# Two-layer post-norm block on eight cores: weight sums one place later, down weights requested behind the transposed tiles, and all silu-up multiplications on VectorE

**Profiler page.** How to read it: one execution, slowest core, us unless ns; L and a number is a source line. 1 busy time by engine, 2 the same in 40 slices (tenths; PEclk the granted TensorE clock), 3 DMA queues, 4 the chain that set the end, 5 groups by cost and what they waited for, 6 DMA issues and landing times.

```text
span 1045.7 us, 17157 instructions; the slowest of 8 cores (1037.7 to 1045.7 us)
## 1 busy us (share of the span) xinstructions
PE 975.6 (93%) x5167; PEld 467.5 (45%) x5167; DVE 563.7 (54%) x991; ACT 470.8 (45%) x787; POOL 233.8 (22%) x238
## 2 busy tenths in 40 slices
PE   8999999999999999979876888999999999999997
PEld 4655444454545454434332333444444444444443
DVE  3243847656566565634845455554586555553333
ACT  3577555656455555423523344443324544443211
POOL 3124502233023330010112233333000333322000
PEclk9999999999999999989997999999999999999999
DMA  9999766444534447466793666645663544420121
GB/s 171 156 127 204 132 126 134 125 103 120 94 105 104 109 100 167 112 120 132 162 192 88 113 121 121 121 81 101 176 197 101 111 81 81 79 44 1 68 84 71
DMA packets 124695, 121.20 MB, mean 116 GB/s; under 512 B 83904, under 2 KB 100416, under 8 KB 121536
## 3 DMA queue, kind: packets, MB, share of 16 engines
q0 software_dynamic: 21648, 50.88, 29.2%
q1 hardware_dynamic: 102816, 69.04, 26.6%
q10 hardware_dynamic: 144, 0.20, 0.1%
HBM read 120.63 MB, written 25.17 MB: 139 GB/s over the span
## 4 chain that ended last, share of the span: by engine, by line
PE 62%; DMA 20%; DVE 6%; issue 4%; SPq 3%; POOL 2%; ACT 2%; DVEq 0%; ACTq 0%; POOLq 0%
PE pb L865 16%; DMA arena<-wgu 15%; PE pb L727 8%; PE pb L794 7%; PE pb L734 4%; PE pb L760 4%; PE pb L674 3%; PE pb L569 3%; PE pb L584 3%; SPq L1682 2%; PE pb L741 2%; PE pb L717 2%; PE pb L499 2%; POOL arena L1648 2%; DMA arena<-xT 2%
## 5 line engine op out<-in xcount | busy, mean ns | idle before, releaser
L794 PE MATMUL pb<-arena 128*128 128x512 f16 x1344 | 296.4, 381 | 37.9 <-DVE arena L1353 23.3
L794 PEld LDWEIGHTS pb<-arena 128*128 128x128 f16 x1344 | 130.6, 98 | 202.4 <-issue 50.1
L865 PE MATMUL pb<-arena 128*128 128x512 f16 (+2 forms) x792 | 166.8, 373 | 0.0
L1648 POOL TENSOR_TENSOR arena<-arena 128x512 f16<-128x512 f16 x72 | 86.2, 1199 | 274.1 <-ACT arena L1085 255.6
L727 PE MATMUL pb<-arena 128*128 128x512 bf16 x512 | 120.8, 379 | 2.4 <-ACT arena L931 2.4
L1624 POOL TENSOR_TENSOR arena<-arena 128x512 f32<-128x512 f32 (+3 forms) x81 | 89.2, 1101 | 150.7 <-ACT arena L996 147.7
L865 PEld LDWEIGHTS pb<-arena 128*128 128x128 f16 x792 | 76.6, 98 | 89.6
L1147 DVE BATCH_NORM_STATS2 st<-arena 128x6 f32<-128x512 f32 x160 | 102.9, 685 | 10.3 <-DVE arena L1268 2.9
L1085 ACT ACTIVATE arena<-arena 128x512 f16<-128x512 f32 x72 | 45.4, 630 | 120.5 <-DVE arena L1353 120.5
L996 ACT ACTIVATE arena<-pb 128x512 bf16<-128x512 f32 (+2 forms) x144 | 78.4, 558 | 30.0 <-PE pb L569 18.2
L914 ACT ACTIVATE rs<-mv,epsc 128x2 f32<-128x2 f32 (+3 forms) x49 | 14.4, 294 | 144.4 <-DVE mv L1379 67.9
(11 more groups left out here) (168 smaller groups left out, 1179.5 us busy)
## 6 DMA issues: line engine op xcount, KB each, us to landing
arena<-wgu POOLq DMA_DIRECT2D x24, 1024.0 KB, 8.5
arena<-x SPq DMA_DIRECT2D x7, 2048.0 KB, 10.7
x2d<-arena SPq DMA_DIRECT2D x32, 256.0 KB, 2.6
y<-arena SPq DMA_DIRECT2D x15, 512.0 KB, 3.0
arena<-xT POOLq DMA_DIRECT2D x6, 1024.0 KB, 25.9
arena<-wdT POOLq DMA_DIRECT2D x12, 512.0 KB, 11.1
od<-arena SPq DMA_DIRECT2D x32, 128.0 KB, 1.8
arena<-od SPq DMA_DIRECT2D x16, 256.0 KB, 5.4
```

The source lines that it names most:

```text
L794: mm = t.matmul(pb[bank][:], w[:, m, ch, :], x[:, ch, :], start=(first and ch == 0), stop=(ch == 3), skip_group_check=not first)
L865: mm = t.matmul(pb[bank][:, 0:hi - lo], hs[h][:, 128 * j:128 * (j + 1)], wd_blk[h // 8][:, h % 8, lo:hi], start=(h == 0), stop=(h == NH - 1))
L1648: g.tensor_tensor(hv, hv, u, OP.mult).then_inc(done, 1)
```

**Old kernel.**

| what | value |
|---|---|
| median of the runs | 1046.72 us |
| the profiled execution: its time / span of its slowest core (core 5) | 1047.05 / 1045.7 us |
| spans of the 8 cores | 1037.7 to 1045.7 us |
| PE / DVE / ACT / POOL busy | 93% / 54% / 45% / 22% |
| DVE busy in 654 to 667 us (about one place) | 7.29 of 13 us |
| GpSimd's multiplications (L1648), 72 of 128x512 f16 | 86.2 us, 1199 ns each |
| VectorE's additions from PSUM in `corner` (L1353), 128x512 f32 | 680 ns each |
| first phase's places / second phase's places | about 558 to 714 us / about 800 to 953 us |

**Computes.**

```python
x = layernorm(x + attn(x))             # layer 0: causal softmax attention, d_k = 128
x = layernorm(x + moe(x))              # 2 of 8 low-rank experts, chosen by the first token
x = layernorm(x + retention(x))        # layer 1: (Q K^T * 0.99^(t-s)) V, D = 1024
# the feed-forward part, in which the change acts (int weights, SCALE = 1/127):
gate = einsum('bsd,hd->bsh', x, w_gate * SCALE)    # HIDDEN = 3072, DIM = 1024
up   = einsum('bsd,hd->bsh', x, w_up * SCALE)
h    = silu(gate) * up
x = layernorm(x + einsum('bsh,dh->bsd', h, w_down * SCALE))
```

**Modification.** Three things are moved. `weight_sums` of a place is now done one place later: parts 0 and 1 of N+2 at the end of place N (before: N+3), parts 2 and 3 of N+1 in place N (before: N+2). GpSimd's queue no longer requests the four pieces of the first block of down weights and weights 2 ahead of the transposed tiles: it waits until all eight tiles of the first phase are transposed, then requests weights 2 and two pieces of down weights; the other ten pieces follow at one each place. And the three multiplications of a place that GpSimd did are now VectorE's.

```diff
+            def multiply(N, row, part, u, ready, count, gate, done):
+                h = 2 * (N % NPR) + row
+                hv = hs[h][:, 512 * part:512 * (part + 1)]
+                v.wait_ge(ready, count)
+                v.wait_ge(gate, N + 1)
+                v.tensor_tensor(hv, hv, u, OP.mult).then_inc(done, 1)
+
+            def multiply_11(N):
+                multiply(N, 0, 0, snap_a[1], c11_sb, 2 * N + 2, g11_sb, h11_sb)
...
                 corner_11(N0)
+                multiply_11(N0)
                 if P:
                     ln4_bias(7)
-                weight_sums(N0 + 2, (0, 1))
                 for N in range(N0, N0 + NPR):
                     n = N - N0
                     last = n == NPR - 1
                     corner(N, Z, snap_w, p_mm[6], sw_sb, c22_sb)
-                    if n + 2 < NPR:
-                        weight_sums(N + 2, (2, 3))
+                    if 0 < n < NPR - 1:
+                        weight_sums(N + 1, (2, 3))
                     v.wait_ge(p_mm[2], 2 * N + 2)
                     v.wait_ge(g12_sb, N + 1)
                     hv = hs[2 * n][:, 512:1024]
                     v.scalar_tensor_tensor(hv, pb[X[N % 2][1]][:], H_IN, hv, OP.mult,
                                            OP.mult).then_inc(h12_sb, 1)
+                    multiply(N, 1, 1, snap_w[1], c22_sb, 2 * N + 2, g22_sb, h22_sb)
                     corner(N, Z, snap_u[N % 2], p_mm[3], su_sb, c21_sb)
                     if not last:
                         corner_11(N + 1)
-                    if n + 3 < NPR:
-                        weight_sums(N + 3, (0, 1))
+                    multiply(N, 1, 0, snap_u[N % 2][1], c21_sb, 2 * N + 2, g21_sb, h21_sb)
+                    if not last:
+                        multiply_11(N + 1)
+                    if n + 2 < NPR:
+                        weight_sums(N + 2, (0, 1))
...
             gather(3)
             gather(7)
-            r_ring.wait_filled(g, ("Q", 7, 7))
             for i in range(4):
-                load_wd(0, i)
-            g.wait_ge(y3_sb, 8)
+                g.wait_ge(x3T_ld[i], 32)
             load_raw(2)
+            load_wd(0, 0)
+            load_wd(0, 1)
             gather(8)
             gather(9)
...
             for P in range(2):
                 N0 = NPR * P
-                multiply_11(N0)
                 for N in range(N0, N0 + NPR):
-                    multiply(N, 1, 1, snap_w[1], c22_sb, 2 * N + 2, g22_sb, h22_sb)
                     if N + 3 < 2 * NPR:
                         g.wait_ge(p_mm[3], 2 * N + 2)
                         load_raw(N + 3)
-                    if N < 8:
-                        if N == 0:
-                            g.wait_ge(sp_sb, 56)
-                        load_wd(1 + N // 4, N % 4)
-                    multiply(N, 1, 0, snap_u[N % 2][1], c21_sb, 2 * N + 2, g21_sb, h21_sb)
-                    if N + 1 < N0 + NPR:
-                        multiply_11(N + 1)
+                    if N < 10:
+                        load_wd((N + 2) // 4, (N + 2) % 4)
```

**Effect.** The edit saved 3.9% of the run time.

| what | before | after |
|---|---|---|
| median | 1046.41 us (1045.64 to 1047.81) | 1006.12 us (1005.67 to 1006.91) |
| ratio, with its 95% interval | | 0.9614 (0.9598 to 0.9631) |
| profiled execution: its time / span of its slowest core | 1047.05 / 1045.7 us (core 5) | 1005.79 / 1004.4 us (core 4) |
| spans of the 8 cores | 1037.7 to 1045.7 us | 1002.0 to 1004.4 us |
| TensorE idle ahead of a feed-forward product (L794) | 37.9 us | 0.6 us |

The kernel is 40.3 us faster. Some executions, whatever the kernel, have the cores of a die at a lower granted clock and are some per cent longer; all times here leave them out, and of the kernel with the multiplications alone moved two executions are left.

What follows compares the result with a forecast made beforehand. The prediction took TensorE as the limit, standing still at two spots: latency loops in the places and the first phase's start. 1046.7 - 22 - 14 = 1010.7, rounded to 1011 us, 8 in 10 between 1003 and 1026.

Steps and rivals of the forecast that it cites:

- The term of the places: In both phases' places, sums one place later open the load loop: about 22 us back of 23.3 us of waits.
- The start: At the first phase's start, requests behind the transposes give back about 12 us of TensorE's wait and 2 of clock.
- The price on VectorE: Three more multiplications each place lift VectorE's 7.3 busy us to 9.4 of about 12.3; corner additions still about 2 us early.
- The route to a slower kernel: VectorE's waits for silu add 1.7 us to each of 24 places, start gives nothing: about 1088 us; slower 0.04.

**Why the prediction was right.**

The forecast was 1011 us, 1003 to 1026, from two gains: 22 us in the places and 14 us at the start of the first phase. Measured were 1006.12 us against 1046.41, inside the range and 5 us below the centre, as both gains were put too low.

**The main cause is the place of the weight sums in VectorE's order.** Before, VectorE stood in front of the sums of weights N+3 until their load, requested after p4(N), had landed (5.82 us of it idle in one place), and the corner additions that p4(N+1) needed were queued behind. So TensorE stopped 18 times, 23.3 us in all. With those sums alone moved one place later these stops were gone and the kernel took 1022.53 us, ratio 0.9745, about 27 of the 40 us. The forecast named this loop. That the load's latency sets the pace when its first consumer comes too soon is shown a second time: with the loads (and the down pieces behind them) requested one place later in the changed kernel, and nothing else touched, it took 1074.04 us. There TensorE itself stood for the load, 45.1 us in 18 stops, and not for VectorE, so that run is a neighbour of the old loop and not its return.

**The term of the places was mis-sized: 22 us forecast, about 26 measured.** It counted the idle time alone, 23.3 us in 18 places, less a little. It left out what a stop costs beside its idle time: 56 matmuls between two stops took 12.25 us, while a whole place without stops takes 12.08. In the stream a matmul starts every 0.216 us (12.08 us over 56) while one takes 0.38 us, so the next ones overlap its end; ahead of a stop nothing does. These 0.17 us times 18 are 3 us more.

**The start: 12 us of the wait and 2 of the clock forecast, 14 and 2 measured.** The wait for the token sums, 14.05 us, is gone whole, since the last transpose is issued at 531.84 us and TensorE has work until 544.8. That it was the traffic of GpSimd's queue ahead of the transposes is shown: with its requests alone moved (the down pieces, weights 2 and two gathers behind them), the transpose that had stood for 16 to 18 us on every core was gone, the last four took 1.3 to 2.4 us each, and the kernel took 1036.60 us against 1049.68. Weights 2 alone are not enough: with them put back ahead of the last transposes, the down pieces and gathers still behind, TensorE waited 1.0 us and the kernel took 1007.56 us. The down pieces are the likely cause of the long wait: before, on the core where the long transpose was issued ahead of weights 2 and the gathers (521.89 against 522.87 us), with only the down pieces requested, it stood for 16.32 us all the same. This is argued from the order and not shown, since no run has the down pieces ahead without the other two. By rows: 23.3 + 3 + 14.05 + 2.1 is 42.4 us, less 0.9 us by which this trace reaches the phase later (541.35 against 540.45 us); the spans differ by 41.3.

**The price on VectorE: 9.4 us of 12.3 a place forecast, 9.0 of 12.1 measured** (9.03 us busy from 607.58 to 619.66 us, one place). The corner additions end at 612.3 us. The next load is requested at 616.51, and with the multiplications alone moved a load was requested 2.43 us after the start of p4; so the second half of p4, four matmuls further, begins at an estimated 614.9, some 2.6 us behind the additions, where about 2 was said. The multiplications gave and took nothing: alone on VectorE they left the kernel at 1047.34 to 1049.11 us against 1048.08 to 1051.12, and with them on GpSimd the rest of the change had all of the gain (1006.96 us; ratio 0.9594 against 0.9614, intervals overlapping). What they do remove is a collision: with GpSimd multiplying, a VectorE addition of 0.69 us took 2.21. The Trainium skill, in "SBUF — State Buffer", section "SBUF: two separate sides", says that VectorE with two SBUF inputs and a GpSimd operation that reads SBUF lock each other out of a shared port pair for whole instructions; the trace agrees in that the addition ended 0.55 us after GpSimd's second multiplication, a little less than its own 0.69 us.

**The route to a slower kernel did not open.** It had VectorE's waits for silu adding 1.7 us to each place. One is there, 0.69 us ahead of the fourth quarter's multiplication in the place at 607 us, in time that VectorE had to spare, and the place took 12.08 us.

**The parts do not simply add.** The requests alone gave 12 us and beside the moved sums about 16: with the sums in their old order every load is waited for, and the first one behind the moved requests took 11.6 us from request to its sums where it had been 9.8; TensorE stopped for 4.07 and 2.33 us, and each stop was followed by 56 matmuls in 13.93 or 13.94 us instead of 12.25, 3.4 us together, at a granted clock that fell to 0.50.

What stays open: why a transpose stands so long behind converting loads of another queue, and what shares the down pieces, weights 2 and the gathers have in its 16 to 18 us. The runs show by how much, not by what within the DMA engines; the lengths of single packets were not looked at.

**What to carry to other kernels.**

When an in-order engine waits for a load in front of work that another engine needs, look for the loop: request, load, first consumer, the work behind it, the release of the buffer. If it is longer than a turn of work, let the consumer come later in the order; here that cost nothing, as three buffers allowed it. Before giving a load less time again, list all its consumers, as the first one may be on another engine: here TensorE needed the load before VectorE's sums held anything up. And in front of transposes on the critical path, put no bulk loads that are not needed until later.

**What the runs showed of the hardware.**

- Stops of nearly the same length had different costs in clock. In the kernel before, a stop of 2.80 us was followed by 56 matmuls in 12.25 us; with the requests alone moved, a stop of 2.33 us was followed by 56 in 13.94 us, and in the kernel with the late load one of 2.11 us by 56 in 12.25 and one of 2.83 us by 56 in 13.93. Of TensorE's two levels, 1.2 and 2.4 GHz, the lower one lasted for part of the piece: with the requests alone moved the granted clock was still 1.00 from 585.8 to 587.0 us, just behind the stop of 2.33 us, and 0.50 from 588 to 590 us, while TensorE was at work. In the kernel before it was 1.00 from 598 to 611 us. The row of before:

```profile
598.51 12.25 PE L794 MATMUL pb<-arena 128*128 128x512 f16 x56 [2.80 <-DVE arena L1353]
```

- A stop has a price besides its idle time, about 0.17 us in this pattern (12.25 against 12.08 us): the end of the last matmul, which in the stream overlaps the next ones.
- The spread between the cores shrank from 8.0 to 2.4 us. Before, the slowest core waited 23.3 us in the places and the four quick ones 18.0 to 18.5, which is about 5 of the 8 us; after, no core waits there for more than 0.5 us.
